# Table tower kernel: the ids of the first unit's gathers in a transfer of their own, and the further tables issued once the first has landed

### What does this kernel compute?

```python
e = jnp.stack([tbl_0[ids[:, 0]], ..., tbl_25[ids[:, 25]]], axis=1)      # 2048 x 26 x 128
combined = jnp.concatenate([e, r_dense_x[:, None, :]], axis=1)
interact = jnp.einsum('bfd,bgd->bfg', combined, combined)
z = interact[:, _TRIU_I, _TRIU_J]                                       # 351 pairs
h = jnp.concatenate([z, r_dense_x], axis=1)
h = jnp.maximum(h @ W_top1 + b_top1, 0.0)
h = jnp.maximum(h @ W_top2 + b_top2, 0.0)
y = h @ W_top3
```

### What was edited?

`idx` is loaded in two transfers on SyncE's queue. The first (2 tiles of 16 tables, 128 bytes for each partition, 16 KB) is SyncE's first; the other (14 tiles, 896 bytes for each partition, 112 KB) is issued behind table 2. ScalarE's queue begins with table 0. Behind the ids of tables 0 and 1 SyncE now waits until table 0 has landed. GpSimd waits for the first part before the gathers of the first unit, for the other before those of the second.

```diff
-        ids_in = sem("ids_in")
+        first_ids_in = sem("first_ids_in")
+        other_ids_in = sem("other_ids_in")
...
+            sp.dma_start(idx[:, 0:UNIT, :], ids_g[:, 0:UNIT, :]).then_inc(first_ids_in, 16)
             load_ids_rows(0, 0)
+
+            sp.wait_ge(held_in[0], 16)
             for o in range(AHEAD, NH):
                 if o % PER_ROW == 0:
                     load_ids_rows(0, o // PER_ROW)
                 load_table(sp, o)
+                if o == AHEAD:
+                    sp.dma_start(idx[:, UNIT:, :], ids_g[:, UNIT:, :]).then_inc(other_ids_in, 16)
             load_dense(0)
...
-            pool.wait_ge(ids_in, 16)
-            for i in range(UNITS):
+            pool.wait_ge(first_ids_in, 16)
+            gather(0)
+            pool.wait_ge(other_ids_in, 16)
+            for i in range(1, UNITS):
                 gather(i)
...
-            act.dma_start(idx[:], ids_g[:, :, :]).then_inc(ids_in, 16)
             for o in range(AHEAD):
                 load_table(act, o)
```

### What does the profiler show before the change?

How to read it: one execution, slowest core, us unless ns; L and a number is a source line. 1 busy time by engine, 2 the same in 40 slices (tenths; PEclk the granted TensorE clock), 3 DMA queues, 4 the chain that set the end, 5 groups by cost and what they waited for, 6 DMA issues and landing times.

```text
span 379.9 us, 9782 instructions
## 1 busy us (share of the span) xinstructions
PE 333.2 (88%) x4178; PEld 315.5 (83%) x4178; DVE 247.8 (65%) x298; ACT 203.5 (54%) x274; POOL 252.2 (66%) x262
## 2 busy tenths in 40 slices
PE   0687649969999999989998999989998999899647
PEld 0587539869899998989898989989898989898545
DVE  3979804995479745994489547973599538952113
ACT  2476375525755466645844575635654585457312
POOL 2888777777777777777777777777777777720000
PEclk9999987999999999999999999999999999999959
DMA  6995423463254623553255425452356225310310
GB/s 254 388 311 146 97 55 105 125 167 77 57 143 106 178 60 94 141 174 84 64 150 148 124 55 146 106 162 72 87 144 179 77 59 155 84 29 2 84 40 0
DMA packets 32377, 44.92 MB, mean 118 GB/s; under 512 B 18791, under 2 KB 20463, under 8 KB 32334
## 3 DMA queue, kind: packets, MB, share of 16 engines
q1 hardware_dynamic: 23080, 25.82, 23.9%
q0 software_dynamic: 8192, 16.79, 16.9%
q10 hardware_dynamic: 1062, 1.69, 1.2%
HBM read 38.07 MB, written 6.20 MB: 117 GB/s over the span
## 4 chain that ended last, share of the span: by engine, by line
PE 53%; DVE 24%; POOL 10%; issue 8%; DMA 4%; ACT 0%; SPq 0%; ACTq 0%; DVEq 0%
DVE hot L650 21%; PE ps_gram L428 15%; PE ps_mix L446 11%; POOL emb L372 10%; PE ps_feat L410 7%; PE ps_feat L411 7%; PE ps_feat L396 5%; PE ps_mix L480 4%; PE ps_feat L446 2%; DMA idx<-in_ids 1%; PE ps_mix L485 1%; DMA products_dram<-gram 1%; DVE h_l L686 1%; PE ps_mix L495 1%; DVE z_l L692 1%
## 5 line engine op out<-in xcount | busy, mean ns | idle before, releaser
L372 POOL DMA_INDIRECT emb<-in_tbl,idx x256 | 251.6, 983 | 83.0 <-issue 76.2
L650 DVE TENSOR_TENSOR hot<-ids_row,ps_rows 128x1024 fp32r<-128x1024 int32 x160 | 186.1, 1214 | 22.0 <-PE ps_feat L411 17.8
L410 PE MATMUL ps_feat<-hot,held_h 128*128 128x256 f32 x640 | 163.3, 294 | 16.6 <-DVE held_l L636 11.3
L558 ACT COPY feat<-ps_feat 128x512 f32<-128x512 f32 x104 | 125.7, 1227 | 76.8 <-PE ps_feat L396 46.0
L411 PE MATMUL ps_feat<-hot,held_l 128*128 128x256 f32 x640 | 158.5, 285 | 0.0
L410 PEld LDWEIGHTS ps_feat<-hot,held_h 128*128 128x128 f32 x640 | 123.9, 194 | 19.1 <-issue 17.0
L411 PEld LDWEIGHTS ps_feat<-hot,held_l 128*128 128x128 f32 x640 | 124.2, 194 | 0.0
L428 PEld LDWEIGHTS ps_gram<-feat 128*54 128x54 f32 x2048 | 56.8, 134 | 9.5 <-issue 5.3
L428 PE MATMUL ps_gram<-feat 128*54 128x54 f32 x2048 | 61.8, 219 | 0.8 <-ACT feat L558 0.8
L396 PE MATMUL ps_feat<-ident,emb 128*128 128x128 f32 x256 | 40.3, 281 | 8.3 <-DMA emb<-in_tbl,idx 8.3
L580 ACT ACTIVATE h_h<-ps_mix,b_sb 128x256 fp32r<-128x256 f32 x29 | 13.8, 475 | 52.4 <-DVE h_x L700 52.0
(11 more groups left out here) (78 smaller groups left out, 250.1 us busy)
## 6 DMA issues: line engine op xcount, KB each, us to landing
ids_row<-in_ids_h SPq DMA_DIRECT2D x40, 256.0 KB, 4.4
products_dram<-gram SPq DMA_DIRECT2D x30, 189.0 KB
held_raw<-in_held SPq DMA_DIRECT2D x8, 512.0 KB, 12.5
emb<-in_tbl,idx POOLq DMA_INDIRECT x256
z_raw<-products_dram SPq DMA_DIRECT2D x93, 26.0 KB
held_raw<-in_held ACTq DMA_DIRECT2D x2, 512.0 KB, 8.6
dense<-in_dense_t SPq DMA_DIRECT2D x8, 128.0 KB
w1z_raw<-in_W_top SPq DMA_DIRECT2D x3, 234.0 KB
```

Of the source, the lines that this page charges most:

```text
L372: pool.indirect_dma_start(emb[:, h, f, :], None, table, bass.IndirectOffsetOnAxis(ap=idx[:, i * UNIT + h, f:f + 1].bitcast(u32), axis=0),) ...
L410: nc.tensor.matmul(dst, held_h[:, o, c, :], hot[:, n % 2, c, :], start=c == 0, stop=False)
L558: nc.scalar.copy(feat_v[:, f, b], src).then_inc(act_out, 1)
L650: nc.vector.tensor_tensor(hot[:, n % 2, chunks, :], bass.AP(ids_row, (n % SLOTS) * UC, [[SLOTS * UC, HR], [0, PC], [1, UC]]), row_nums[:, ...
```

### What were the times without the change?

| what | value |
|---|---|
| median of 3 runs | 380.98 us (380.67 to 381.51) |
| the profiled execution's own time | 381.93 us |
| its span, first to last instruction | 379.9 us |
| mean granted TensorE clock | 0.978 |
| PE busy | 333.2 us (88%) |
| DVE busy | 247.8 us (65%) |
| ACT busy | 203.5 us (54%) |
| POOL busy | 252.2 us (66%) |

### Did it help?

Run time went down by 0.71%.

| | before | changed |
|---|---|---|
| median | 380.67 us (5 runs, 379.32 to 381.51) | 378.02 us (5 runs, 376.73 to 378.91) |
| profiled execution, its time / span | 381.93 / 379.9 us | 378.91 / 376.8 us |
| mean granted clock | 0.978 | 0.964 |

The ratio is 0.9929, 95% interval 0.9904 to 0.9954: 2.65 us faster, between 1.8 and 3.7. Forecast were 2.2 us.

The account below looks back on a forecast made before the run. The first unit's 32 GpSimd gathers were taken to bound the kernel. Terms: ids -2.2, stretched gathers, tables 0 and 1, SyncE's wait and clock 0 each; sum -2.2 from the 380.98 median gives 378.8 us, range 375.6 to 380.6.

Parts of the forecast that it names:

- What bounds: First unit: its 32 GpSimd gathers set its end, later units keep what it gains; table line has 2.5 us slack.
- The first ids: Head of SyncE's queue: 16 KB of ids land at 4.2, GpSimd starts at 4.5, 2.2 us sooner.
- the rival drawn from it: Head: the ids land no sooner, GpSimd starts at 6 to 7 as before, 380.9 us; chance 0.14.
- The stretched gathers: First unit's gathers, lengthened by VectorE's low parts: change set at 0, with 0.9 us either way.
- Tables 0 and 1: ScalarE's queue without ids: tables issued 0.45 us sooner, table 0 landing at 6.5 to 7; alone worth nothing.
- SyncE's wait: SyncE's loads behind table 0: table 2 lands at about 11, the wait is covered, cost 0.
- the third rival: Tables too late: table 2 lands at 21.8, costing 4.0 us, 385.0; decides from a landing at 17.8; chance 0.07.
- The clock: End of first unit: TensorE's clock falls in the wait for bank 7, 2.5 us lost as before; change 0.
- the clock holds: End of first unit: bank 7's wait shrinks to about 0.9 us, 2.5 us more won, 376.3; chance 0.15.

Follow-up runs that it names:

- the second one of the same kernel: The changed kernel run again unaltered, beside the kernel before: 378.26 us, ratio 0.9945.
- The filled kernel: Changed kernel plus 12 unused TensorE products ahead of each of the two last banks' transposes in the first unit: 377.68 us, ratio 0.9891 to the kernel before.
- shorter stretches alone: Changed kernel with each held table's low part made in two instructions of 512 columns instead of one of 1024: 378.07 us, ratio 0.9913.
- two more edits: Changed kernel with two-instruction low parts, plus weights' low parts early and ScalarE's weight casts ahead of the last two held tables: 369.37 us, ratio 0.9717.

### Why was the prediction right, point by point?

- **What bounds.** Right. The gathers of the first unit set its end, and later units followed it: from bank 7 on all rows moved by 3.0 us together.
- **The first ids.** The step took a landing at 4.2 and GpSimd at 4.5; it was 4.11 and 4.39. The reason given, rows taken in turn with those of the other queue, fits but is not shown, and the size of the rows matters little (3.4 us for 128 bytes, 3.8 for 1 KB). The weight lies on what the text only touched: the ids now stand ahead of the broadcast rows on their queue, not beside them on the other. The rule of the Trainium skill against small transfers ("DMA: Bandwidth & Descriptors", Rules for kernel authors) is borne out in that eight times the bytes cost only 0.4 us. But the rival drawn from it, that the small load lands hardly earlier, failed, as the gain comes from the place. The fixed cost of 2.0 us by the same page (Anatomy of one DMA), from which the prediction had a landing at 2.8, is fitted there to transfers issued by GpSimd; this one, on SyncE's queue at the head, took 3.37 us and landed at 4.11.
- **The stretched gathers.** Set at 0 with 0.9 either way. The profiled execution had -0.75, the second one of the same kernel -0.18: chance, as the range allowed. The 0.45 between forecast and median is no more than this and the noise.
- **Tables 0 and 1.** The term was mis-sized: 6.5 to 7 was taken for table 0, 4.73 measured. It cost nothing in the sum, since the line has slack.
- **SyncE's wait.** Set at 0 and covered, as said: table 2 at 11.46 (forecast 11), and with the split the wait costs nothing that a run shows. Its cost by itself, 1.2 us without the split, fits the text's reason that table 0's early landing is the cover, but does not show it. It came at a landing of table 2 of 14.8, below the 17.8 from which I had it decide, and in a profile where bank 7 was not late. So that point of the third rival is wrong or there is another path, of which the fall of the clock behind the second unit's wait is the only one seen; this stays open.
- **The clock.** The loss stayed the same in the profiled execution (7.5 us from bank 7's transposes to the second unit, before and after), as forecast, but that was luck in part. TensorE's waits were 2.00 and 1.22 us rather than one of 3, and the clock fell in the first of them. In the second profile of the same kernel the stretch took 6.4 us, so the term set at 0 moves by 1.1 from one execution to the next. The rival "the clock holds" put 2.5 us on it. The filled kernel needed 5.4, so 2.1 us against the first profile and 1.0 against the second, and in its own profile the next wait took back nearly all.

### What carries over to other kernels?

Look at what moves beside a small, urgent load, not only at its own size. Here putting it first, ahead of broadcast loads, brought the first gather 1.9 us forward, and cutting it to an eighth another 0.4. Where several engines stand within 2 or 3 us of each other, a gain on one shows in the time only when the others are moved too: shorter stretches alone gave no clear gain, and 369.4 us with two more edits. Filling TensorE's waits kept its clock up in the profiles, but in the time its gain of 1 to 2 us is at the edge of the noise; with the waits shortened, filling added nothing. And where the clock falls changes between executions of one kernel, so a loss to it is not read from a single profile.

### What did the runs show of the hardware?

A load that gives one 2 KB row to 128 partitions filled all 16 engines at 111 GB/s, against 413 in a stretch of mostly table rows. The granted clock held over the same wait of 2.3 us in five profiles and fell in it or just behind it in four, by no rule that these runs show. It also held over a wait of 2.46 us, only to fall 0.8 us behind its end. A VectorE instruction cut in two let a GpSimd gather in between: the longest stretched gathers but one took 1.31 us instead of 1.85. And the last unit's store to DRAM took between 3.95 and 5.14 us in the profiled executions, with no change in its code.
